# A macaron block: the order of scale, half-beta add and scatter in expert dispatch, and who writes the spare records

**Profile.** One profiled execution on the slowest core, in us unless ns is written; L12 is line 12 of the kernel. 1 busy time (PEld: TensorE's weight loads), 2 busy tenths in 40 slices (PEclk: granted clock), 3 DMA queues, 4 the chain that ended last, 5 costly groups with the idle time before them and its releaser, 6 DMA issues. The chain is left out here.

```text
span 1214.8 us, 23433 instructions
## 1 busy us (share of the span) xinstructions
PE 982.9 (81%) x7416; PEld 809.5 (67%) x7417; DVE 761.5 (63%) x1787; ACT 418.9 (34%) x783; POOL 549.9 (45%) x731
## 2 busy tenths in 40 slices
PE   3222499999995599999999999999664299999996
PEld 2221399999994257676868686758453199999995
DVE  4434167676764458969595958894432266777774
ACT  3331134343431155253434342632121133434342
POOL 2456244444444514647373736572323334444443
PEclk9999999999998699979797969996856599999998
DMA  8712622222220010001010101010700312222220
GB/s 291 263 64 115 262 54 55 62 57 61 55 65 19 25 36 19 1 8 65 8 62 6 64 9 61 9 45 27 270 28 26 108 42 64 57 62 62 54 67 11
DMA packets 42142, 82.64 MB, mean 68 GB/s; under 512 B 7839, under 2 KB 23391, under 8 KB 41185
## 3 DMA queue, kind: packets, MB, share of 16 engines
q1 hardware_dynamic: 32240, 48.74, 13.9%
q0 software_dynamic: 9840, 33.11, 7.0%
HBM read 48.46 MB, written 34.15 MB: 68 GB/s over the span
## 5 line engine op out<-in xcount | busy, mean ns | idle before, releaser
L725 PE MATMUL ps_y<-wo_high,hidden_t_high 128*128 128x256 f32 x560 | 163.2, 291 | 5.3 <-DVE hidden_t_low L657 5.2
L725 PE MATMUL ps_y<-wo_high,hidden_t_low 128*128 128x256 f32 x560 | 159.1, 284 | 0.0
L725 PE MATMUL ps_y<-low,hidden_t_high 128*128 128x256 f32 x560 | 158.8, 284 | 0.0
L607 POOL TENSOR_TENSOR z_rstd<-z_var_eps,minus_half 128x1 f32<-128x1 f32 x70 | 49.9, 713 | 214.5 <-DVE z_var_eps L682 214.5
L1189 POOL TENSOR_TENSOR arena<-arena 128x512 f32<-128x512 f32 x80 | 111.1, 1420 | 37.9 <-DVE arena L1348 37.9
L725 PE MATMUL ps_h<-w_high,xn_t_high 128*128 x280 | 117.9, 421 | 1.1 <-DVE xn_t_low L647 0.9
L725 PE MATMUL ps_h<-w_high,xn_t_low 128*128 x280 | 111.5, 398 | 0.0
L725 PEld LDWEIGHTS ps_y<-wo_high,hidden_t_high 128*128 128x128 f32 x560 | 107.0, 191 | 6.7 <-issue 6.3
L725 PE MATMUL ps_h<-low,xn_t_high 128*128 x280 | 111.2, 397 | 0.0
L809 ACT ACTIVATE hidden_t_high<-ps_ht 128x512 fp32r<-128x512 f32 x140 | 76.2, 595 | 92.2 <-PE ps_ht L757 92.2
L725 PEld LDWEIGHTS ps_y<-low,hidden_t_high 128*128 128x128 f32 x560 | 106.9, 191 | 0.0
(11 more groups left out here) (232 smaller groups left out, 2236.3 us busy)
## 6 DMA issues: line engine op xcount, KB each, us to landing
row<-rows_by_expert SPq DMA_DIRECT2D x70, 264.0 KB, 3.0
low<-low_weights POOLq DMA_DIRECT2D x5, 1024.0 KB, 10.5
rows<-in_L_attn_x SPq DMA_DIRECT2D x8, 512.0 KB, 7.5
arena<-in_L_ffn_W SPq DMA_DIRECT2D x4, 1024.0 KB, 11.4
arena<-in_L_ffn_b SPq DMA_DIRECT2D x8, 512.0 KB, 14.9
low_weights<-low SPq DMA_DIRECT2D x1, 4096.0 KB, 13.0
arena<-after_ffn SPq DMA_DIRECT2D x8, 512.0 KB, 4.3
row_out<-after_ffn SPq DMA_DIRECT2D x8, 512.0 KB, 4.1
```

The source lines that it names most:

```text
L607: g.tensor_tensor(rs_z[p][:], ve_z[p][:], sh.lane[:, 0:1], ALU.pow).then_inc(s["z_rstd"], 1)
L725: m = mm.matmul(out_, lhs, rhs, start=first and n == 0, stop=last and n == 3 * len(pairs) - 1)
```

**Old kernel.**

| | before |
|---|---|
| median time, us | 1207.22 |
| profiled execution, us | 1216.55 |
| its span in the trace, us | 1214.8 |
| POOL busy, us | 549.9 |
| VectorE (DVE) busy, us | 761.5 |
| TensorE (PE) busy, us | 982.9 |
| first POOL scatter of dispatch 1, us from the span's start | 30.32 |
| end of the last spare scatter of dispatch 1 | 127.40 |
| first gathered tile used by POOL in FFN 1 | 136.48 |

**Computes.**

```python
def _L0_ffn_ref(x, W_router, W1, b1, Wo, bo, ln_gamma, ln_beta):      # 4 experts, top 1
    expert_idx = jnp.argmax(x @ W_router, axis=-1)
    h = jax.nn.gelu(jnp.einsum('th,ehi->tei', x, W1) + b1, approximate=False)
    intermediate = jnp.einsum('te,tei->ti', jax.nn.one_hot(expert_idx, E), h)
    return _layer_norm(intermediate @ Wo + bo + x, ln_gamma, ln_beta)
...
x = L0_attn_x                                                         # (8, 512, 256)
x = x + 0.5 * _L0_ffn_ref(_layernorm(x), ...)
x = x + _L0_attn_ref(_layernorm(x), ...)                              # a linear-attention layer
x = x + 0.5 * _L0_ffn_ref(_layernorm(x), ...)
```

**Change tried.** In `choose_experts`, POOL's scale of a batch is made one step earlier, ahead of the scatter two batches back, and VectorE adds half beta to a batch one step later. In `attention`, POOL's two adds (half beta and the token number) move from the end of a step to the start of the scatter one step on. In both, the spare records are written by SP with plain DMAs at addresses loaded from `spare_at`, one row per expert, in place of POOL's indirect DMAs; POOL no longer waits for the stores at the end of the block, and the FFN's SP waits for both kinds.

```diff
-ROWS_STORED = 16 * (NT + E)
+ROWS_STORED = 16 * NT
...
-    v.tensor_scalar(spare_at[:], totals, sh.lane_id[:, 0:1], None, ALU.add).then_inc(spare_made, 1)
+    v.tensor_scalar(spare_at[:], totals[0:1, :], 0.0, None, ALU.add).then_inc(spare_made, 1)
...
+def put_spare(sp, sh, bucket, spare_at, spare_made):
+    sp.wait_ge(spare_made, 1)
+    for e in range(E):
+        at = sp.value_load(spare_at[0:1, e:e + 1], min_val=0, max_val=SPARE)
+        sp.dma_start(bucket[ds(at, P), :], sh.spare_rows[:]).then_inc(sh.spare_put, 16)
...
             # choose_experts, SP
                 more_loads(sp)
+                put_spare(sp, sh, bucket, spare_at, s["spare"])
...
             # choose_experts, POOL
+                scale(0)
                 for b in range(B + 2):
-                    if b < B:
-                        scale(b)
+                    if b + 1 < B:
+                        scale(b + 1)
                     if b > 1:
                         scatter(b - 2)
                     if b in LOW_BY_POOL:
                         low(LOW_BY_POOL[b])
-                pool.wait_ge(s["spare"], 1)
-                for e in range(E):
-                    put(g, last_row, bucket, spare_at[:, e:e + 1], sh.spare_rows[:]).then_inc(rows_made, 16)
-                pool.wait_ge(rows_made, ROWS_STORED)
-                pool.wait_ge(s["spare_put"], 16)
...
             # choose_experts, VectorE
                     if b > 1:
                         choose(b - 2)
-                    if b < B:
-                        beta(b)
+                    if 0 < b <= B:
+                        beta(b - 1)
                     if b > 1:
                         slots(b - 2)
...
             # ffn, SP
-                sp.wait_ge(rows_made, stored_rows)
+                sp.wait_ge(rows_made, ROWS_STORED * turn)
+                sp.wait_ge(sh.spare_put, 16 + 16 * E * turn)
...
             # attention, SP
                 step(B, False, False, True)
+                put_spare(sp, sh, bucket, spare_at, s["spare"])
...
             # attention, POOL
                 def scatter(seq):
+                    upto(pool, "zn_made", seq + 1)
+                    g.tensor_tensor(whole[:, :, 2 * C:RW], whole[:, :, 2 * C:RW], one_batch[:], ALU.add)
+                    g.tensor_tensor(xr, xr, sh.half_beta[:].unsqueeze(1).to_broadcast([P, TB, C]), ALU.add
+                                    ).then_inc(s["row_made"], 1)
                     upto(pool, "row_made", seq + 1)
                     upto(pool, "slots", seq + 1)
...
-                    if c:
-                        upto(pool, "zn_made", i)
-                        g.tensor_tensor(whole[:, :, 2 * C:RW], whole[:, :, 2 * C:RW], one_batch[:], ALU.add)
-                        g.tensor_tensor(xr, xr, sh.half_beta[:].unsqueeze(1).to_broadcast([P, TB, C]), ALU.add
-                                        ).then_inc(s["row_made"], 1)
...
                 rounds(pool, step)
-                pool.wait_ge(s["spare"], 1)
-                for e in range(E):
-                    put(g, last_row, bucket, spare_at[:, e:e + 1], sh.spare_rows[:]).then_inc(rows_made, 16)
-                pool.wait_ge(rows_made, 2 * ROWS_STORED)
```

More of the change, by code:

```diff
@@ L144, in place_ffn_weights @@
     sh.did_high = sh.sem("did_high")
+    sh.spare_put = sh.sem("spare_put")
     sh.low_kept = sh.sem("low_kept")
@@ L276, in choose_experts @@
         slot_at = sh.sb("slot_at", [P, NT], U32, ctx=own)
-        spare_at = sh.sb("spare_at", [P, E], U32, ctx=own)
+        spare_at = sh.sb("spare_at", [1, E], I32, ctx=own)
         pt = [sh.ps("ps_xt", [P, CC, T], ctx=own) for _ in range(2)]
@@ L283, in choose_experts @@
         names = ("ready var scale xn pt xt lt_ps lt lg eq routed hot sums ps_places multiplied slots beta totals "
-                 "spare tabled spare_put")
+                 "spare tabled")
         s = {k: sh.sem("first_" + k) for k in names.split()}
@@ L296, in _ @@
                 start_ffn_loads(sp, sh, d)
-                sp.dma_start(bucket[SPARE:SPARE + P, :], sh.spare_rows[:]).then_inc(s["spare_put"], 16)
+                sp.dma_start(bucket[SPARE:SPARE + P, :], sh.spare_rows[:]).then_inc(sh.spare_put, 16)
                 more_loads(sp)
+                put_spare(sp, sh, bucket, spare_at, s["spare"])
             @block.gpsimd
@@ L516, with ffn @@
 LOW_BY_POOL = {5: 1, 7: 3}
-def ffn(sh, bucket, rows_made, stored_rows, loaded, dst, first_row, expert, also=None):
+def ffn(sh, bucket, rows_made, turn, loaded, dst, first_row, expert, also=None):
     nc = sh.nc
@@ L1046, in attention @@
         slot_at = a_("slot_at", [P, TB], U32)
-        spare_at = a_("spare_at", [P, E], U32)
+        spare_at = a_("spare_at", [1, E], I32)
         bands = {m: (P if m == 1 else HALF, 2 * m) for m in [1] + NARROW}
@@ L1899, in macaron @@
         choose_experts(sh, x, bucket, rows_made, first_row, expert, ffn_in, attention_loads)
-        ffn(sh, bucket, rows_made, ROWS_STORED, [(sh.ffn_in, FFN_LOADED)], x1, first_row, expert, keep_low)
+        ffn(sh, bucket, rows_made, 1, [(sh.ffn_in, FFN_LOADED)], x1, first_row, expert, keep_low)
         attention(sh, x1, bucket, rows_made, first_row, expert, low, ffn_in["b1"])
-        ffn(sh, bucket, rows_made, 2 * ROWS_STORED, [(sh.low_back, 16 * (E + 1)), (sh.b1_back, 16 * E)], out,
+        ffn(sh, bucket, rows_made, 2, [(sh.low_back, 16 * (E + 1)), (sh.b1_back, 16 * E)], out,
             first_row, expert)
```

**Estimate beforehand.** The prediction took no engine to bound the first dispatch, but a ring of POOL and other engines waiting for one another. Gains of 32 + 10 + 3 = 45 us took 1207 to 1162 us, range 1148 to 1180.

**After the run.** Change in run time: -6.8%.

The changed kernel took 1128.59 us, median of four runs (1120.38 to 1137.04), against 1211.18 us for the kernel before in the same comparison (four runs): a ratio of 0.9321, with a 95% interval of 0.9214 to 0.9429. The ratios of this study leave out disturbed runs, so they need not equal the quotient of the medians. The profiled pair lies further apart than the medians (95.9 against 82.6 us), since the execution profiled before was slower than its median and the one profiled after was faster.

A forecast was written before the change was run, and what follows sets the result against it.

The forecast's parts named there:

- The step that failed: In attention, POOL's beta adds were said to move within POOL's idle time, with a gain near zero.
- the new order: First dispatch: scaling ahead of a scatter whose slots don't depend on it lets normalising run beside scatters; 32 us.
- POOL's own work: First dispatch, first scatter to first spare record: 32 scatters 41 us, four scales 5, two weight differences 9; 55 us.
- The forecast's idle time of 6.44 us: First dispatch: POOL was said to stand idle 6.44 us ahead of every group of four scatters.
- Spare records and the end of the block: Both dispatches: spare scatters go to SP, 10 us; last scatters' landing overlaps the end of the block, 3 us.
- The sum: Whole kernel: 32 + 10 + 3 = 45 us gained, from 1207 to 1162 us.
- strongest way to end slower: POOL's adds fall onto each of eight attention batches' path, dispatch stays bound by VectorE's order: 1218 us; slower: 0.02.

**Why the forecast was wrong.**

The main cause of the measured gain is one that the forecast priced at zero: the later place of POOL's two adds in attention, of which the half-beta add is the long one. In the profiled executions the stretch from attention's first load to the last batch's load shrank by 54.9 us, of 95.9 us in all; with the two adds alone put back, the kernel took 1173.02 us in place of 1128.59, 44.4 us longer, of 82.6 us between the medians.

- **The step that failed**: "In attention the beta adds move within POOL's idle time, near zero". POOL did have the time, 17 to 20 us of idle time ahead of six of the eight groups of scatters before. The step asked only what the add cost POOL, not what it did to the engine beside it. Before, the 2.35 us add began 0.57 us ahead of VectorE's last multiply of RK, the tile of receptances and keys, and held it up (2.88 us in place of 1.23), and TensorE, which waits for that multiply, stood idle 1.94 us in place of 0.29. Behind that gap the granted clock fell to its lower level, 1.2 GHz of 2.4 (0.53 in the mean of the 18 us that followed): 16 products took 3.68 us in place of 2.00, and the way from the transposes of the keys, right behind the gap, to the next batch's first products of RK 18.79 us in place of 10.94. So a collision worth 1.65 us cost 9.1 us a steady batch (60.87 against 51.80 us).
- The Trainium skill, in "SBUF — State Buffer", section "Who interferes with whom", says that a VectorE instruction with two SBUF inputs contends with a GpSimd instruction that reads SBUF, and that issue order decides who blocks. The rows agree: the multiply has both inputs in SBUF, it started second, and it ended 1.10 us after the add, which is nearly its own 1.23 us. In the kernel after the multiply starts first, and POOL's short operation beside it takes 0.90 us in place of 0.20.
- **That the idle TensorE did it, and not the collision itself, was shown from both sides.** With the adds put back and extra matmuls in the gap, the multiply was as late as ever, but the products took 2.00 us and the kernel 1136.08 us, not 1173.02. With the adds in their new place and TensorE held idle by ACT alone, 1.45 us of idle time left the clock full in six of six batches (1135.34 us), and 2.11 us of it brought the slow products back in five of seven batches, with periods of some 61 us (1183.25 us).
- **How much of the 54.9 us this explains**: from one batch's transposes of its normalised rows to the next batch's, the six steps between the second batch and the last took 59.5, 61.0, 60.9, 66.3, 53.1 and 63.4 us before, and 51.7, 51.8, 51.8, 51.8, 51.4 and 57.9 after: 47.7 us less. Before, the multiply was held up in all six and the clock fell in five. In the fifth step it stayed, and that step is longer by the delay of the multiply alone: 53.1 - 51.4 = 1.7 us. After, only the last of the six has a held-up multiply, and the clock fell there too. In the fourth and sixth step before, the next batch's first products were slow as well (32 in 3.68 us, not 2.00), which made them dearer than the others.
- Another 7.0 us of the 54.9 lie in the last batch, where no multiply was held up (1.22 us before, 1.23 after). The clock was low there ahead of the gap in both kernels; before, it stayed low (0.50 from 889 to 903 us), and after, it had risen by the transposes of the keys. Why it rose in one and not in the other was not tested.
- **First dispatch, mechanism right, size off**: the forecast gave the new order 32 us. With that order alone undone the first tile came at 129.50 us, not 103.11: 26.4 us. The term that was too small is POOL's own work. It was priced at 55 us plus 5 of waits, from the shortest rows; it took 65.7 us with under 1 us of waits, since a scatter took 1.16 us in the mean, not 0.97, and a 1/std of four columns 1.92 us, not 1.06. The trace before had a mean of 1.13 us for the scatter already; its 1/std took 1.06 us in the mean, so the longer ones could not be read there. The forecast's idle time of 6.44 us stood ahead of five of the eight groups, not of every group.
- **Spare records and the end of the block, right**: 13 us were forecast for both dispatches; the traces show 7.0 us in the first and 6.5 in the second, 13.5 us. They were not undone by themselves; of the 82.6 us between the medians, 44.4 for the adds and 23.8 for the first dispatch's order leave 14.4.
- **The sum** of the forecast, 45 us, stands against 13.5 + 26.4 = 39.9 us for the parts that it priced; the rest of the gain is attention's.
- The forecast's strongest way to end slower, adds that fall onto the path of each batch (put at 1218 us, without a working), did not come: in a steady batch the first of the two adds starts when the multiply has ended, at 592.2 us. A collision still came in one place: in the second-last batch, in which POOL has no later rows to scale first, the multiply took 2.98 us beside the add, and the clock fell once.

**What to carry to other kernels.**

Where the granted clock dips in the middle of a stage that is full of matmuls, look at the last idle stretch of TensorE ahead of the slow products, and then at who held up the engine that TensorE waited for; a delay of 1.65 us was worth 9 us in most of the batches here. An elementwise operation on an engine with idle time is not free to stand anywhere: compare the duration of what runs beside it with the same line elsewhere in the trace (2.88 us against 1.23). And price a pipeline's new bound by the mean of its rows, not by the shortest one, and allow for rows that grow when the engines overlap more (1/std from 1.06 to 1.92 us here).

**What the runs showed that was not expected.**

Idle stretches of the same length did not always cost the clock. Before, the gap was 1.94 to 2.08 us in six batches; the clock fell in five, and in one it stayed (TensorE's timeline of the kernel before):

```profile
772.54 0.87 PE L1615 MATMUL banks<-ident,RK 128*128 128x128 f32 x6 [1.94 <-DVE RK L1315]
...
773.92 2.00 PE L1647 MATMUL banks<-v,weights 128*128 128x64 f32 x16
```

With the adds put back it fell in four of six such batches, and with TensorE held 2.11 to 2.12 us in five of seven. The last batch, where TensorE has less work, is another case: a gap of 1.35 us was followed by slow products before, and one of 1.36 us by fast ones after, but the clock was low ahead of the gap already in both (eight transposes in 1.97 us, where a steady batch takes 1.04). TensorE's timeline of the kernel before:

```profile
883.65 1.97 PE L1507 MATMUL banks<-ident,row_out 128*128 128x128 f32 x8 [2.19 <-ACT row_out L1770]
...
889.28 1.54 PE L1615 MATMUL banks<-ident,RK 128*128 128x128 f32 x6 [1.35 <-DVE RK L1315]
```

and of the kernel after:

```profile
801.44 1.97 PE L1511 MATMUL banks<-ident,row_out 128*128 128x128 f32 x8 [1.83 <-ACT row_out L1774]
...
806.93 0.88 PE L1619 MATMUL banks<-ident,RK 128*128 128x128 f32 x6 [1.36 <-DVE RK L1319]
```

So a gap of some 2 us is a risk of some 8 us each time rather than a fixed cost. That may also be why runs of one kernel lie apart (1120.4 and 1120.6 us, 1136.6 and 1137.0 us after, at mean clocks of 0.944 to 0.945 and 0.931): two falls more would make such a step. This was argued from the size and not shown, since only one execution has a trace.

The Trainium skill, in "TensorE: Matmul & The Clock Gate", section "What's actually happening", says that "the default state is throttled, and activity releases the throttle", and that the window by which the chip judges it runs free of the kernel. The rows agree with the first (28 records of extra matmuls in the gap kept the clock at 1.00), and the mixed outcomes behind equal gaps (five of six before) would fit the second, which no run here shows.
